# Causal attention plus a linear FFN: z and output of a tile in one PSUM bank, neighbouring tiles in two banks

## The edit

The banks `z_ps` and `o_ps` are used in turn by even and odd tiles. A tile has its z in columns 0 to 127 of its bank and its output product in columns 128 to 383 of the same bank. The z products of tile k now wait for the sum of tile k - 2 (`acc_added`), and no longer for `z_hi` and `z_lo` of tile k - 1. The output product keeps its wait for `z_hi` and `z_lo` of its own tile and loses the wait for the sum of the tile before it. The order of the instructions on every engine stays, and the weights arrive as before.

```diff
--- before.py
+++ after.py
@@ -223,6 +223,13 @@
         m_ps = ps("m_ps", [P, BANK], F32)
         x_ps = [z_ps, o_ps]
 
+        def z_bank(k):
+
+            return x_ps[par(k)][:, 0:P]
+
+        def o_bank(k):
+            return x_ps[par(k)][:, P:P + D]
+
         def w_part(buffer, h, j):
             return buffer[:, h % W_BUFS, j, :].rearrange("p (k h) -> p k h", k=KD)
 
@@ -516,13 +523,12 @@
                     if k % QT == 0:
                         pe.wait_ge(piece_hi_done, split_by_act(after("v", head_of(k), NC - 1)))
                         pe.wait_ge(piece_lo_done, after("v", head_of(k), NC - 1))
-                    if exists(k - 1):
-                        pe.wait_ge(z_hi_ready, tiles(k - 1))
-                        pe.wait_ge(z_lo_ready, tiles(k - 1))
+                    if exists(k - 2):
+                        pe.wait_ge(acc_added, tiles(k - 2))
                 for b in (range(0, n // 2), range(n // 2, n))[part]:
-                    mm(z_ps[:, 0:P], v_hi[:, hp, b, :], pt_hi[:, pt, b0 + b, :], start=(b == 0), stop=False)
-                    mm(z_ps[:, 0:P], v_hi[:, hp, b, :], pt_lo[:, pt, b0 + b, :], start=False, stop=False)
-                    last = mm(z_ps[:, 0:P], v_lo[:, hp, b, :], pt_hi[:, pt, b0 + b, :], start=False, stop=(b == n - 1))
+                    mm(z_bank(k), v_hi[:, hp, b, :], pt_hi[:, pt, b0 + b, :], start=(b == 0), stop=False)
+                    mm(z_bank(k), v_hi[:, hp, b, :], pt_lo[:, pt, b0 + b, :], start=False, stop=False)
+                    last = mm(z_bank(k), v_lo[:, hp, b, :], pt_hi[:, pt, b0 + b, :], start=False, stop=(b == n - 1))
                 if part == 1:
                     last.then_inc(pv_done, 1)
 
@@ -583,12 +589,10 @@
                     return
                 pe.wait_ge(z_hi_ready, tiles(ko))
                 pe.wait_ge(z_lo_ready, tiles(ko))
-                if exists(ko - 1):
-                    pe.wait_ge(acc_added, tiles(ko - 1))
                 zp, h = par(ko), head_of(ko)
-                mm(o_ps[:, 0:D], z_hi[:, zp, :], wo_part(w_hi, h), start=True, stop=False)
-                mm(o_ps[:, 0:D], z_hi[:, zp, :], wo_part(w_lo, h), start=False, stop=False)
-                mm(o_ps[:, 0:D], z_lo[:, zp, :], wo_part(w_hi, h), start=False, stop=True).then_inc(out_full, 1)
+                mm(o_bank(ko), z_hi[:, zp, :], wo_part(w_hi, h), start=True, stop=False)
+                mm(o_bank(ko), z_hi[:, zp, :], wo_part(w_lo, h), start=False, stop=False)
+                mm(o_bank(ko), z_lo[:, zp, :], wo_part(w_hi, h), start=False, stop=True).then_inc(out_full, 1)
 
             def slot(k):
                 scores(k)
@@ -906,7 +910,7 @@
                 dve.wait_ge(out_full, tiles(ko))
                 dve.wait_ge(out_scale_ready, tiles(ko))
                 t = tile_of(ko)
-                v.scalar_tensor_tensor(acc[:, t, :], o_ps[:, 0:D], out_scale[:, ko % 8:ko % 8 + 1], acc[:, t, :],
+                v.scalar_tensor_tensor(acc[:, t, :], o_bank(ko), out_scale[:, ko % 8:ko % 8 + 1], acc[:, t, :],
                                        ALU.mult, ALU.add).then_inc(acc_added, 1)
                 if head_of(ko) == H - 1:
                     dve.wait_ge(acc_added, tiles(ko))
@@ -916,13 +920,13 @@
                 zp = par(kv)
                 if exists(kv):
                     dve.wait_ge(pv_done, tiles(kv))
-                    v.tensor_scalar(z_hi[:, zp, :], z_ps[:, 0:P], z_down(tile_of(kv)), None, ALU.mult).then_inc(z_hi_ready, 1)
+                    v.tensor_scalar(z_hi[:, zp, :], z_bank(kv), z_down(tile_of(kv)), None, ALU.mult).then_inc(z_hi_ready, 1)
                 if exists(kh):
                     dve.wait_ge(exp_done, tiles(kh))
                     v.reciprocal(row_rec[:, par(kh):par(kh) + 1], row_sum[:, par(kh):par(kh) + 1]).then_inc(rec_done, 1)
                 if exists(kv):
                     dve.wait_ge(z_hi_ready, tiles(kv))
-                    v.scalar_tensor_tensor(z_lo[:, zp, :], z_ps[:, 0:P], z_down(tile_of(kv)), z_hi[:, zp, :],
+                    v.scalar_tensor_tensor(z_lo[:, zp, :], z_bank(kv), z_down(tile_of(kv)), z_hi[:, zp, :],
                                            ALU.mult, ALU.subtract).then_inc(z_lo_ready, 1)
 
             def normaliser(kh):
```

## The computation

```python
def attention(x, W_K, W_Q, W_V, W_O):
    k = einsum('ihd,bpd->biph', W_K, x)
    q = einsum('ihd,bpd->biph', W_Q, x)
    v = einsum('ihd,bpd->biph', W_V, x)
    scores = einsum('biph,biqh->biqp', k, q)          # causal mask follows
    attn = softmax(masked / sqrt(128), axis=-1)
    z = einsum('biqp,biph->biqh', attn, v)
    return einsum('df,bqf->bqd', W_O, z_flat)         # z_flat: the heads side by side

def ffn(x, factors, bias):                            # 8 factors of 256 x 256
    return einsum('btd,rde->bte', x, factors) / sqrt(8) + bias

x = x + attention(layernorm(x), W_K, W_Q, W_V, W_O)
x = x + ffn(layernorm(x), factors, bias)
```

## The kernel as it stood

| | us |
|---|---|
| median of 3 runs | 1164.23 |
| lowest, highest | 1162.98, 1164.34 |
| the profiled execution's own time | 1165.97 |
| its span in the trace | 1164.2 |
| mean granted TensorE clock | 0.985 |

### Its profile

One profiled execution on the slowest core, in us unless ns is written; L12 is line 12 of the kernel. 1 busy time (PEld: TensorE's weight loads), 2 busy tenths in 40 slices (PEclk: granted clock), 3 DMA queues, 4 the chain that ended last, 5 costly groups with the idle time before them and its releaser, 6 DMA issues.

```text
span 1164.2 us, 30315 instructions
## 1 busy us (share of the span) xinstructions
PE 1119.2 (96%) x11976; PEld 829.2 (71%) x11976; DVE 910.4 (78%) x2504; ACT 765.1 (66%) x1084; POOL 631.2 (54%) x323
## 2 busy tenths in 40 slices
PE   5689999999999999999999999999999999999887
PEld 3447677777777777677777767777776867777676
DVE  7577878778787877878787887878787787778885
ACT  3467676676767667676766767676667767666752
POOL 2155765556565546555554646565565646456552
PEclk7999999999999999999999999999999999999998
DMA  5158778687887978888787788879678877779861
GB/s 185 42 106 151 134 127 156 132 151 137 140 151 131 152 137 147 139 146 139 133 157 130 149 141 150 139 121 169 123 153 132 153 137 134 138 131 146 153 127 59
DMA packets 582507, 159.42 MB, mean 137 GB/s; under 512 B 574048, under 2 KB 580320, under 8 KB 582368
## 3 DMA queue, kind: packets, MB, share of 16 engines
q1 hardware_dynamic: 582368, 157.49, 75.4%
HBM read 12.71 MB, written 2.10 MB: 13 GB/s over the span
## 4 chain that ended last, share of the span: by engine, by line
PE 90%; DVE 6%; ACT 2%; issue 1%; DMA 0%; POOL 0%; DVEq 0%; ACTq 0%
PE m_ps L451 13%; PE z_ps L523 10%; PE z_ps L525 10%; PE z_ps L524 10%; PE s_ps L572 10%; PE s_ps L574 10%; PE s_ps L573 10%; PE m_ps L460 7%; PE o_ps L589 2%; PE o_ps L591 2%; PE o_ps L590 2%; PE s_ps L578 1%; PE s_ps L451 1%; DVE neg_max L894 1%; DVE neg_max_half L892 1%
## 5 line engine op out<-in xcount | busy, mean ns | idle before, releaser
L417 POOL TENSOR_TENSOR p_lo<-prob,p_hi 128x1280 f16<-128x1280 f32 (+15 forms) x256 | 573.0, 2253 | 476.2 <-ACT p_hi L694 476.2
L523 PE MATMUL z_ps<-pt_hi,v_hi 128*128 128x128 f16 x2176 | 391.7, 220 | 7.7 <-DVE z_lo L925 6.4
L524 PE MATMUL z_ps<-pt_lo,v_hi 128*128 128x128 f16 x2176 | 391.8, 220 | 0.0
L525 PE MATMUL z_ps<-pt_hi,v_lo 128*128 128x128 f16 x2176 | 391.7, 220 | 0.0
L705 ACT ACTIVATE prob<-s_ps,exp_bias,c_score 128x1280 f32<-128x1280 f32 (+15 forms) x256 | 322.6, 1260 | 87.1 <-DVE exp_bias L900 87.1
L694 ACT CAST p_hi<-prob 128x1280 f16<-128x1280 f32 (+15 forms) x256 | 279.6, 1092 | 1.9
L523 PEld LDWEIGHTS z_ps<-pt_hi,v_hi 128*128 128x128 f16 x2176 | 214.7, 99 | 31.3 <-issue 13.1
L524 PEld LDWEIGHTS z_ps<-pt_lo,v_hi 128*128 128x128 f16 x2176 | 213.4, 98 | 16.9
L572 PE MATMUL s_ps<-k_hi,q_hi 128*128 128x512 f16 (+3 forms) x640 | 222.4, 348 | 2.8 <-DVE q_lo L787 1.5
L573 PE MATMUL s_ps<-k_lo,q_hi 128*128 128x512 f16 (+3 forms) x640 | 222.4, 347 | 0.0
L574 PE MATMUL s_ps<-k_hi,q_lo 128*128 128x512 f16 (+3 forms) x640 | 219.9, 347 | 0.0
(11 more groups left out here) (125 smaller groups left out, 1738.8 us busy)
## 6 DMA issues: line engine op xcount, KB each, us to landing
w_raw<-in_weights SPq DMA_DIRECT2D x16, 512.0 KB, 4.7
pt_hi<-p_hi SPq DMA_TRANSPOSE x256, 3.7
pt_lo<-p_lo SPq DMA_TRANSPOSE x256, 3.5
acc<-in_L_attn_x SPq DMA_DIRECT2D x4, 512.0 KB, 6.1
f_raw<-in_L_ffn_factors SPq DMA_DIRECT2D x1, 2048.0 KB, 9.1
out_x<-f_raw SPq DMA_DIRECT2D x16, 128.0 KB, 1.7
bias_row<-in_L_ffn_bias SPq DMA_DIRECT2D x1, 128.0 KB, 9.1
```

The source lines that it names most:

```text
L417: nc.gpsimd.tensor_tensor(out=p_lo[:, p_place(k), columns(k)], in0=prob[:, p_place(k), columns(k)], in1=p_hi[:, p_place(k), columns(k)], o ...
L523: mm(z_ps[:, 0:P], v_hi[:, hp, b, :], pt_hi[:, pt, b0 + b, :], start=(b == 0), stop=False)
L524: mm(z_ps[:, 0:P], v_hi[:, hp, b, :], pt_lo[:, pt, b0 + b, :], start=False, stop=False)
L525: last = mm(z_ps[:, 0:P], v_lo[:, hp, b, :], pt_hi[:, pt, b0 + b, :], start=False, stop=(b == n - 1))
```

## Expected

TensorE was taken to bound the middle and a loop between VectorE and TensorE the last 64 us. Savings of 3.8 + 2.2 = 6.0 us turn 1164.2 into 1158.2 us, range 1153.5 to 1162.8 us.

## On the chip

Run time went down by 0.67%.

The changed kernel took 1156.38 us (median of 4 runs, 1155.7 to 1157.09), against 1164.28 us for the kernel before beside it (1162.98 to 1165.09): 7.9 us less, a ratio of 0.9933 with a 95% interval of 0.9916 to 0.995. The profiled executions lie further apart, 1165.97 and 1155.7 us with spans of 1164.2 and 1153.9 us: the one of before took longer than any of its four runs beside the changed kernel, and the other is the fastest of its four. So the 10.3 us between the spans are more than the change is worth.

A forecast was written before the change was run, and what follows sets the result against it.

The forecast's parts named there:

- TensorE bounds the middle, and only waiting can be won there.: From 100 to 600 us: TensorE busy 497.9 of 500 us at clock 1.00; no work removed, only waits can shrink.
- Short waits are hidden by the modelled ends: one of 0.25 us in each of 15 heads, 3.8 us.: Middle heads: first z product starts 0.31 us after the mask product, usually 0.06; 0.25 us per head, 3.8 us.
- Half of the 4.4 us of waits at the end is saved, 2.2 us, since the first part of z leaves the loop.: Last slots: half of 4.4 us of waits for z_lo after 1100 us saved, 2.2 us; VectorE's work and FFN limit it.
- a loop from VectorE to TensorE and back sets the pace of the end: Last 64 us: TensorE busy for 50.2 of them, paced by that loop; VectorE idles 0.70 us for the output product.
- The rival to a slower time: End loop: VectorE's reads of z and output product lengthen, costing some 3 us in all, to 1167 us; slower, chance 0.04.

## Review

### Why the prediction was right, and where one of its terms was not

The forecast was 1158.2 us with a range from 1153.5 to 1162.8 us, and faster by over 0.2% with a chance of 0.77. The kernel took 1156.38 us, 7.9 us less than before.

**The main cause.** TensorE was kept waiting for `z_lo` of the tile before. Giving z of neighbouring tiles different banks let that wait be dropped. With the wait put back for all tiles and the banks still in turn, the kernel took 1164.4 us, the time of before and 8.0 us more than the changed kernel. Up to the last head the wait cost time only in the few slots that have nothing between the scores and z: 29 steps between products, two in a head, shortened by 4.6 us in all, and no others changed. With those 29 tiles alone free of the wait the same 4.6 us are there in the trace. The rest, 3.3 us of the 7.9 us, was gained behind them, in the last head and the FFN, from shorter waits and a different clock; their shares are not settled.

**"TensorE bounds the middle, and only waiting can be won there."** Right. Its busy time from 100 to 600 us hardly moved, 497.9 and 498.6 us, while it got 25 more products into the stretch.

**"Short waits are hidden by the modelled ends: one of 0.25 us in each of 15 heads, 3.8 us."** Right in kind and place, a little small. The distance between the start of the mask product and the start of z fell from 0.31 to 0.06 us in one slot of each head, as forecast. There was a second slot in each head but the first, 0.12 us against 0.06, that one look at one place did not show; with it the term is 4.6 us. The waits table had none of this: a product of 128 columns is shown as 0.22 us long and the next can start 0.06 us after it, so a stall of 0.25 us left 0.09 us without a product, which no wait was listed for, and one of 0.06 us left none. "Perfetto Trace Analysis" in the Trainium skill (Tensor Engine Instruction) says that the profiler works out the end of a product from its size and does not observe it; the busy times of 497.9 and 498.6 us, with 25 products between them, agree.

**"Half of the 4.4 us of waits at the end is saved, 2.2 us, since the first part of z leaves the loop."** This is the term that was mis-sized: the end gave 3.3 us. The two halves of the change, as medians:

| | last head waits | last head free |
|---|---|---|
| heads before it wait | 1164.4 | 1160.35 |
| heads before it free | 1156.62 | 1156.38 |

The last head's freedom is worth 4.1 us in the first row and 0.2 us in the second. These medians mix runs at different clocks, so the traces say more. The next table has what each kernel gained on the kernel before, found from the starts of the same products. The columns are stages of the kernel before; us, negative where it lost.

| free of the wait for `z_lo` | to 100 us | to 1060 us | to 1152 us | last 12 us |
|---|---|---|---|---|
| no tile | -0.05 | 0.06 | -0.14 | -0.08 |
| all tiles (the change) | -0.25 | 4.59 | 3.19 | 2.73 |
| all but the last head | -0.13 | 4.61 | 1.13 | 2.72 |
| the last head alone | 0.02 | 0.05 | 2.62 | 2.72 |
| all but the 29 tiles | 1.64 | 0.04 | 3.08 | 2.72 |
| the 29 tiles alone | 1.33 | 4.60 | 0.76 | 2.72 |

The middle gains 4.6 us wherever the 29 tiles are free. The third column gains 2.6 to 3.2 us where the last head is free and 0.8 to 1.1 us where it waits, so that there its waits cost some 2 us (3.19 less 1.13 is 2.1), much as forecast. That a loop from VectorE to TensorE and back sets the pace of the end was argued and not read from a row; from 1100 to 1120 us VectorE was busy for 18.4 of the 20 us. What the forecast did not have at all, and so put at nothing, is TensorE's clock. In the third column it goes with the 0.8 to 1.1 us that are gained without the last head's waits: the kernel before and the one with all waits back have two short stretches at the lower clock there, and the others one. In the profiled executions of these two, the granted clock of the last 15 us was 0.77, and four FFN products in it took 1.91 us where they take 1.03 us at full clock. In the others it was 0.99 or 1.00, and this alone is the 2.7 us of the last column, since the work and its waits are the same there. The first column does not follow the waits either: the two kernels that gained in it had a clock of 0.93 over the first 100 us, the others 0.88 or 0.90.

**What stays open.** Why the clock falls at the end in one execution and not in another, and how much of the 7.9 us between the medians it makes. The work of the last 15 us and its waits of 1.03 and 1.62 us are the same in all kernels. Each kernel has one profiled execution; the two with the fall were slower than the median of their kernels (1165.97 and 1166.19 us), and the mean clock over the span differs between runs of one kernel, as from 0.984 to 0.990 with all waits back. So it is not shown that the dropped waits keep the clock up. Nor does the mean clock account for the differences between the kernels: with all waits back, five runs at 0.990 had a median of 1163.99 us, against 1160.26 us for the four runs at 0.990 or 0.991 of the kernel with the last head alone free. Of 18 runs of the kernel before, five had a mean clock of 0.990 or more and a median span of 1161.2 us, and eight had one under 0.986 and a median of 1163.3 us. So some 2 us go with the clock there, and even the better of these are above the changed kernel's 1153.9 to 1155.3 us. Whether the two halves of the change really fail to add up, or only the clocks of their runs make it seem so, has not been settled.

**The rival to a slower time**, that reading one bank while TensorE writes the other lengthens VectorE's reads, fell: `z_lo` took 0.29 us before and after, and the same banks with all waits back gave a ratio of 1.0003.

**The other dropped wait**, for the sum of the tile before, was rightly left out of the sum: with it back the kernel took 1156.32 us.

### What to carry to other kernels

When TensorE is shown as busy for all of a stretch, look at the distance between the starts of its products where it goes from one group to the next, above all where a filler between them is missing; stalls about as short as a product's shown length appear in no table of waits, and here 29 of them, of 0.25 and 0.06 us, were worth 4.6 us. Then free exactly those places and see whether the rest matters. At a kernel's thin ends, compare the granted clock stage by stage before you put a change of time down to waits: where two parts tried alone seem not to add up, as 4.1 and 0.2 us did here, first look whether the runs had the same clock.

### What had not been expected of the hardware

TensorE's clock fell late in a kernel that had kept it at 1.00 for a thousand microseconds, though no wait of TensorE there was longer than 2.6 us. In the last 15 us it was 0.77 in the two profiled executions with all waits in place and 0.99 or 1.00 in the six others, behind the same two waits of 1.03 and 1.62 us. With one profiled execution of each kernel, that the dropped waits decide this is not shown. The first 100 us had clocks from 0.88 to 0.93, and the kernels were up to 1.9 us apart at their end, which does not follow the waits either.
